# Layer norms tile by tile, small side operands in PSUM, and some row statistics on ScalarE in the opening of a gated cross-attention and feed-forward kernel

### What does this kernel compute?

```python
def fake_quant(x, scale, zp):                 # uint8 grid
    q = jnp.clip(jnp.round(x / s + z), 0, 255); return (q - z) * s
def _quant_act(x2d, reorder_index, 128):      # fp8 by blocks of 16, last 128 columns coded twice
    xr = (x2d / g)[:, reorder_index]
    normal, q1 = _fp8_block_qdq(xr[:, :n]), _fp8_block_qdq(outl)
    q2 = _fp8_block_qdq(outl - q1)
# w_gate, w_up: 2752 x 1024, w_down: 1024 x 2752, each coded as int4 by blocks of 16
x = x + tanh(g_xattn) * matmul(fake_quant(layernorm(x)), fake_quant(ctx))   # 2 x (512x1024 @ 1024x1024)
h = silu(A @ Wg.T * g) * (A @ Wu.T * g)       # A = _quant_act(layernorm(x))
x = x + tanh(g_ffn) * (_quant_act(h) @ Wd.T * gm)
```

### What was edited?

- The norm of x and the norm of x1 are taken for one tile at a time, by operations on 128x1 columns with the other factors as per-partition scalars, where they were taken for groups of 2 or 4 tiles by operations on 128x2 and 128x4.
- The block maxima of x1's normed tiles (`bmx`) and the intermediate of the twice-coded columns (`fold_u`) are in PSUM. The first addition of the fold is a new call on GpSimd (`small_a`).
- The scales of weight pieces that VectorE brings back are read from PSUM; GpSimd brings back pieces 1, 3, 4, 7 (before: 0, 2, 3, 6, 7).
- Sum and squares of x for tiles 6 and 7 are taken by ScalarE (`sum_x`, `square_x`), two context tiles (9 and 12) are coded by VectorE.
- All five lists of calls have a new order, that of the 16 opening products too.

```diff
-OPENING = (("U", 0), ("P", 0), ("P", 1), ("U", 1), ("U", 2), ("U", 3), ("P", 2), ("P", 3),
-           ("P", 4), ("U", 4), ("U", 5), ("P", 5), ("U", 6), ("P", 6), ("P", 7), ("U", 7))
+OPENING = (("U", 0), ("P", 0), ("P", 1), ("U", 1), ("U", 2), ("P", 2), ("U", 3), ("U", 4),
+           ("P", 3), ("U", 5), ("P", 4), ("P", 5), ("P", 6), ("U", 6), ("U", 7), ("P", 7))
-POOL_BACK = (0, 2, 3, 6, 7,)
+POOL_BACK = (1, 3, 4, 7)
+STATS_ACT = (6, 7)
+STATS_DVE = (0, 1, 2, 3, 4, 5)
-        bmx = h_in[:, 0, 2 * H:2 * H + NT * NBA].rearrange("p (t b) -> p t b", t=NT)
+        a_coef = h_in[:, 0, 2 * H:2 * H + NT * NBA].rearrange("p (t b) -> p t b", t=NT)
+        fold_u = tb[2][:, 0:2 * SELECT]
+        bmx = tb[3][:, 4 * NBA:8 * NBA].rearrange("p (s b) -> p s b", s=4)
...
+            def small_a(q):
+                t = 2 * q
+                pool.wait_ge(a_scaled, t + 2)
+                pool.wait_ge(ro_ready, t + 2)
...
+                pool.tensor_tensor(ro_h[:, :, :], ro_a[:, t % 4:t % 4 + 2, :], xn_all[:, t:t + 2, H - SELECT:H], ALU.add)\
+                    .then_inc(small_ready, 1)
...
+            def sum_x(t):
...
+                act.activation(xn_all[:, 0, :], x_all[:, t, :], ACT.Identity, accum_out=x_sum[:, t, 0:1]).then_inc(x_summed, 1)
+            def square_x(t):
...
+                act.activation(xn_all[:, 1, :], x_all[:, t, :], ACT.Square, bias=n_mean[:, t:t + 1], accum_out=x_sq[:, t:t + 1])\
+                    .then_inc(x_squared, 1)
...
-            def layernorm(n, ts, mul, add=None):
-                r, m = rstd[:, ts], ln_mul[:, ts]
-                dve.wait_ge(sqrt_done[n], 1)
-                step(dve.tensor_tensor(r, sq[:, ts], sq[:, ts], ALU.mult))
-                step(dve.tensor_tensor(r, r, ve[:, ts], ALU.add))
+            def layernorm(n, t, mul, add=None):
+                r, m, root = rstd[:, t:t + 1], ln_mul[:, t:t + 1], sq[:, t:t + 1]
+                dve.wait_ge(sqrt_done[t], n)
+                step(dve.tensor_scalar(r, root, root, ve[:, t:t + 1], ALU.mult, ALU.add))
                 step(dve.reciprocal(r, r))
-                step(dve.scalar_tensor_tensor(out=m, in0=r, scalar=mul, in1=sq[:, ts], op0=ALU.mult, op1=ALU.mult))
+                step(dve.tensor_scalar(m, r, mul, root, ALU.mult, ALU.mult))
                 if add is None:
-                    dve.tensor_tensor(ln_add[:, ts], m, n_mean[:, ts], ALU.mult).then_inc(ln_ready[n], 1)
+                    dve.tensor_scalar(ln_add[:, t:t + 1], m, n_mean[:, t:t + 1], None, ALU.mult).then_inc(ln_ready[t], 1)
...
-                step(dve.tensor_scalar(a_scale[:, t, :], bmx[:, t, :], 1.0 / FP8_MAX, a_low[:, t:t + 1], ALU.mult, ALU.max))
-                dve.reciprocal(bmx[:, t, :], a_scale[:, t, :]).then_inc(coef_ready, 1)
+                step(dve.tensor_scalar(a_scale[:, t, :], bmx[:, t % 4, :], 1.0 / FP8_MAX, a_low[:, t:t + 1], ALU.mult, ALU.max))
+                dve.reciprocal(a_coef[:, t, :], a_scale[:, t, :]).then_inc(coef_ready, 1)
...
-                step(dve.tensor_tensor(ro_h[:, :, :], ro_a[:, t % 4:t % 4 + 2, :], xn_all[:, t:t + 2, H - SELECT:H], ALU.add))
...
-                dve.tensor_tensor(blocks(small), blocks(small), spread(coef), ALU.mult).then_inc(fold_begun, 1)
+                dve.tensor_tensor(blocks(fold_u), blocks(small), spread(coef), ALU.mult).then_inc(fold_begun, 1)
...
-                step(dve.scalar_tensor_tensor(out=small, in0=mg, scalar=MAGIC_FLOOR, in1=small, op0=ALU.max, op1=ALU.add))
+                step(dve.scalar_tensor_tensor(out=fold_u, in0=mg, scalar=MAGIC_FLOOR, in1=fold_u, op0=ALU.max, op1=ALU.add))
```

More of the change, by code:

```diff
@@ L197, in gated_block @@
         prm_ready = sem("prm_ready")
-        var_ready = [sem(f"var_ready{i}") for i in range(5)]
-        sqrt_done = [sem(f"sqrt_done{i}") for i in range(5)]
-        ln_ready = [sem(f"ln_ready{i}") for i in range(5)]
+        var_ready = [sem(f"var_ready{i}") for i in range(NT)]
+        sqrt_done = [sem(f"sqrt_done{i}") for i in range(NT)]
+        ln_ready = [sem(f"ln_ready{i}") for i in range(NT)]
         x_coded = [sem(f"x_coded{i}") for i in range(2)]
@@ L214, in gated_block @@
         stats_done = sem("stats_done")
+        x_summed = sem("x_summed")
+        x_mean = sem("x_mean")
+        x_squared = sem("x_squared")
         x1_ready = sem("x1_ready")
@@ L512, in _ @@
             store_x1(3)
+            order_columns(slice(2, 4))
             store_x1(4)
@@ L515, in _ @@
             turn_piece(0)
+            store_x1(5)
+            order_columns(slice(4, 6))
             load_piece(5)
             turn_piece(1)
-            store_x1(5)
-            order_columns(slice(2, 6))
+            store_x1(6)
+            load_piece(6)
             turn_piece(2)
-            load_piece(6)
+            store_x1(7)
+            order_columns(slice(6, 8))
             turn_piece(3)
@@ L764, in _ @@
             scale(1, buf(1))
-            back_open(0)
             scale(2, buf(2))
+            lo_open(0)
             start_pool(0)
-            lo_open(0)
+            back_open(1)
+            scale(3, buf(3))
             lo_open(1)
@@ L790, in _ @@
             scale_a(3)
+            small_a(1)
             start_pool(4)
@@ L793, in _ @@
             lo_a(2)
+            scale_a(4)
             lo_a(3)
-            scale_a(4)
             scale_a(5)
+            small_a(2)
             start_pool(6)
@@ L801, in _ @@
             scale_a(6)
+            scale_a(7)
+            small_a(3)
             scale(7, buf(7))
-            scale_a(7)
             back_open(7)
-            scale(8, buf(8))
-            lo_open(7)
             lo_a(6)
             lo_a(7)
+            lo_open(7)
+            scale(8, buf(8))
             scale(9, buf(9))
+            scale(10, buf(10))
             lo_open(8)
-            scale(10, buf(10))
             lo_open(9)
@@ L901, in square_x1, with norm @@
                     .then_inc(x1_squared, 1)
-            def norm(n, t):
-                act.wait_ge(ln_ready[n], 1)
-                act.wait_ge(x1_set, n - 1)
+            def norm(t):
+                act.wait_ge(ln_ready[t], 2)
+                act.wait_ge(x1_set, t // 2 + 1)
                 if t >= 2:
                     act.wait_ge(ctx_coded[t - 2], 3 if t < 6 else 2)
+                else:
+                    act.wait_ge(x_summed, len(STATS_ACT))
+                    act.wait_ge(x_squared, len(STATS_ACT))
                 act.activation(xn_all[:, t, :], x_all[:, t, :], ACT.Identity, bias=ln_add[:, t:t + 1],
@@ L990, in _ @@
             code_ctx(5)
+            root(1, 0)
             code_ctx(6)
-            root(0, slice(0, 4))
             code_ctx(7)
             code_ctx(8)
-            code_x(0, 0)
+            quantise_x(0)
             col_out(0)
-            code_ctx(9)
+            root(1, 1)
             aT_out(0)
             code_ctx(10)
-            code_x(0, 1)
             code_ctx(11)
-            code_ctx(12)
+            code_x(1)
+            root(1, 2)
+            code_ctx(13)
+            code_ctx(14)
@@ L1003, in _ @@
             aT_out(1)
-            code_ctx(13)
-            code_x(0, 2)
-            code_ctx(14)
+            code_x(2)
+            quantise_x(2)
+            root(1, 3)
             code_ctx(15)
-            code_x(0, 3)
+            sum_x(6)
+            code_x(3)
+            aT_out(2)
+            quantise_x(3)
+            root(1, 4)
+            col_out(1)
+            aT_out(3)
+            code_x(4)
             square_x1(0)
-            root(1, slice(4, 8))
-            quantise_x(3)
@@ L1012, in _ @@
-            aT_out(2)
+            quantise_x(4)
+            sum_x(7)
+            square_x(6)
+            root(1, 5)
             square_x1(1)
[L1014 to L1020, removed]
+            root(2, 0)
+            aT_out(4)
+            square_x(7)
+            root(1, 6)
+            code_x(5)
+            norm(0)
+            root(1, 7)
+            code_x(6)
@@ L1021, in _ @@
             quantise_x(5)
             round_w(0, buf(0))
[L1023 to L1026, removed]
+            quantise_x(6)
+            code_x(7)
             aT_out(5)
-            square_x1(2)
+            root(2, 1)
+            round_w(1, buf(1))
+            hi_open(0)
+            keep_outliers(0)
             aT_out(6)
[L1030 to L1033, removed]
+            whole_w(1)
@@ L1034, in _ @@
+            norm(1)
             aT_out(7)
             magic_a(0)
+            round_w(2, buf(2))
             hi_open(1)
             keep_outliers(1)
+            round_w(3, buf(3))
+            square_x1(2)
+            whole_w(3)
+            hi_open(2)
+            magic_a(1)
             square_x1(3)
+            root(2, 2)
             square_x1(4)
-            round_w(2, buf(2))
-            whole_w(2)
-            magic_a(1)
             square_x1(5)
-            hi_open(2)
-            round_w(3, buf(3))
@@ L1046, in _ @@
-            whole_w(3)
-            root(3, slice(2, 6))
             round_w(4, buf(4))
```

(188 more changed lines are left out.)

219 lines of the change are left out of this document (116 added, 103 removed).

### Where does the old version spend its time?

One profiled execution on the slowest core, in us unless ns is written; L12 is line 12 of the kernel. 1 busy time (PEld: TensorE's weight loads), 2 busy tenths in 40 slices (PEclk: granted clock), 3 DMA queues, 4 the chain that ended last, 5 costly groups with the idle time before them and its releaser, 6 DMA issues.

```text
span 803.1 us, 10357 instructions
## 1 busy us (share of the span) xinstructions
PE 732.5 (91%) x3472; PEld 333.7 (42%) x3472; DVE 560.2 (70%) x951; ACT 303.0 (38%) x386; POOL 342.5 (43%) x204
## 2 busy tenths in 40 slices
PE   2488317999999999999999999999999999999998
PEld 0134113455444444444444444444444444444443
DVE  3569999994565757565757575756989888988700
ACT  4679575443242525243434343431322222231300
POOL 3426878686484747574858575740000000000000
PEclk9999757999999999999999999999999999999999
DMA  8842767449388889979797979774267463645310
GB/s 307 323 157 89 173 132 190 89 110 211 102 178 197 180 201 182 219 173 227 150 240 160 223 169 238 163 175 160 55 149 215 136 185 100 164 132 122 99 51 26
DMA packets 228884, 131.56 MB, mean 164 GB/s; under 512 B 201712, under 2 KB 212976, under 8 KB 227824
## 3 DMA queue, kind: packets, MB, share of 16 engines
q1 hardware_dynamic: 228848, 131.12, 66.1%
HBM read 61.88 MB, written 19.66 MB: 102 GB/s over the span
## 4 chain that ended last, share of the span: by engine, by line
PE 78%; DVE 15%; DMA 2%; issue 2%; ACT 1%; SPq 1%; POOL 0%; DVEq 0%; ACTq 0%
PE acc L1308 49%; PE acc L1375 28%; DVE big L1578 2%; DMA big<-in_ctx_dram 2%; PE acc L1250 1%; DVE tb L1506 1%; DVE h_in L1524 1%; DVE big L1478 1%; DVE h_in L1532 1%; DVE ln_mul L1435 1%; DVE wbuf_all L1611 1%; DMA mid<-big 1%; DVE ro_h L1600 1%; DVE w_inv L1512 1%; SPq L346 0%
## 5 line engine op out<-in xcount | busy, mean ns | idle before, releaser
L1308 PE MATMUL acc<-mid 128*128 128x512 f16 x1920 | 416.0, 380 | 0.5 <-DMA mid<-big 0.5
L1308 PEld LDWEIGHTS acc<-mid 128*128 128x128 f16 x1920 | 187.7, 98 | 227.5 <-issue 1.8
L1375 PE MATMUL acc<-big,mid 128*128 128x512 f16 x1040 | 224.6, 380 | 0.0
L1375 PEld LDWEIGHTS acc<-big,mid 128*128 128x128 f16 x1040 | 101.6, 98 | 122.9
L820 POOL TENSOR_TENSOR h_in<-wbuf_all,h_in 128x1024 f16<-128x1024 f32 (+1 forms) x56 | 114.4, 2043 | 86.2 <-ACT h_in L1129 86.1
L714 POOL TENSOR_TENSOR wbuf_all<-wbuf_all,w_inv 128x1024 f32<-128x1024 f32 (+1 forms) x67 | 126.1, 1887 | 47.0 <-DVE w_inv L1512 46.9
L1506 DVE TENSOR_REDUCE tb<-wbuf_all 128x64 f32<-128x1024 f32 (+1 forms) x67 | 78.9, 1178 | 45.0 <-DMA wbuf_all<-in_L_ffn_w_gate_dram 22.7
L916 ACT ACTIVATE wbuf_all<-wbuf_all 128x1024 f32<-128x1024 f32 (+1 forms) x67 | 68.1, 1016 | 92.4 <-POOL wbuf_all L714 92.4
L1620 DVE SCALAR_TENSOR_TENSOR h_out<-acc,silu 128x256 f32<-128x256 f32 (+1 forms) x88 | 36.2, 411 | 85.2 <-ACT silu L976 50.9
L1129 ACT ACTIVATE h_in<-wbuf_all 128x1024 f16<-128x1024 f32 (+1 forms) x56 | 56.9, 1016 | 102.1 <-DVE wbuf_all L1518 102.1
L1518 DVE SCALAR_TENSOR_TENSOR wbuf_all<-wbuf_all,tb 128x1024 f32<-128x1024 f32 (+1 forms) x56 | 65.1, 1163 | 3.4 <-ACT wbuf_all L916 3.1
(11 more groups left out here) (148 smaller groups left out, 585.6 us busy)
## 6 DMA issues: line engine op xcount, KB each, us to landing
h_in<-h_d SPq DMA_DIRECT2D x8, 1376.0 KB, 6.9
wbuf_all<-in_L_ffn_w_gate_dram SPq DMA_DIRECT2D x21, 512.0 KB, 4.1
wbuf_all<-in_L_ffn_w_up_dram SPq DMA_DIRECT2D x21, 512.0 KB, 4.3
h_d<-h_out SPq DMA_DIRECT2D x80, 128.0 KB, 3.5
big<-in_ctx_dram SPq DMA_DIRECT2D x16, 512.0 KB, 8.7
wbuf_all<-in_L_ffn_w_down_dram SPq DMA_DIRECT2D x16, 512.0 KB, 4.3
big<-in_x_dram SPq DMA_DIRECT2D x8, 512.0 KB, 9.4
x_d<-big SPq DMA_DIRECT2D x8, 512.0 KB, 3.0
```

The costliest lines, as they stand in the source:

```text
L1308: last = pe.matmul(acc[m % 4][:, 0:cols], a_t[:, s, left, k, :], w[:, right, k, 0:cols], start=(k == 0 and left == 0 and right == 0), stop ...
L1375: last = pe.matmul(acc[2 * i + hf][:], left[:, k - ks.start, :], right[:, k, hf * MW:(hf + 1) * MW], start=(k == 0 and left is hi and righ ...
```

### What were the times without the change?

| | before |
|---|---|
| median of 3 runs | 805.05 us |
| profiled execution, its time / its span | 804.9 / 803.1 us |
| TensorE busy | 732.5 us (91%) |
| VectorE busy | 560.2 us (70%) |
| ScalarE busy | 303.0 us (38%) |
| GpSimd busy | 342.5 us (43%) |
| VectorE busy, each 10 us from 60 to 180 us | 9.68 9.68 9.76 9.66 9.86 9.55 9.72 9.21 9.66 9.48 9.76 9.52 |
| TensorE busy, the same stretches | 9.13 8.49 6.87 0.00 0.00 1.76 7.38 8.28 10.00 10.00 10.00 10.00 |
| TensorE granted clock, the same stretches | 1.00 1.00 1.00 0.60 0.50 0.50 0.84 0.68 1.00 1.00 1.00 1.00 |

### What was predicted before the run?

VectorE was taken to bound the stretch from 60 to 180 us; about 22 us off less added work left about 12 us net, some 60% reaching TensorE, about 7.5 us: 797.5 us predicted, range 790.5 to 803 us.

### Faster or slower?

Change in run time: -1.5%.

The changed kernel takes 792.73 us (median of 4 runs, 791.74 to 793.53), the kernel before 805.12 us in the same session: 12.4 us less, ratio 0.9845 with a 95% interval of 0.9828 to 0.9862. The profiled execution spans 790.7 us for 803.1 us.

What follows compares the result with a forecast made beforehand.

Steps and rivals of the forecast that it cites:

- VectorE bounds the stretch; the kernel shortens by as much as the start and tile 6 come earlier.: VectorE full from 60 to 180 us, TensorE full after tile 6 at 184 us; the gain equals how much both come earlier.
- Small operations wait while GpSimd works.: On VectorE: maxima, norm operations and fold lose time beside GpSimd; with the fold's first addition moved, about 22 us come off.
- at least halve: The fold's first rounding on VectorE, 1167 ns, should at least halve, saving 2.4 us over four.
- PSUM maxima save 8 x 0.63 = 5.0 us.: VectorE's 128x64 scaling takes 854 ns with both sides in SBUF, 224 ns reading PSUM: 5.0 us saved over eight.
- an added cost: One more weight piece brought back by VectorE, adding 1.5 us.
- 7.5 us in all: The part of VectorE's net shortening by tile 6 that was to reach TensorE: about 7.5 us.
- about 12 us: VectorE's net shortening by tile 6: about 22 us off, less added x1 norms 5, x norms 3, weight piece 1.5 us.
- only some 60%: Share of VectorE's net saving reaching TensorE; two more x1 additions precede the first fold, GpSimd and DMA turns lie between.
- ScalarE also gets four x statistics, and later norms hold the attention back.: ScalarE, busy 9 of 10 us from 50 to 80 us, makes x1 late: about 808 us; chance of slower 0.08.

### Why was the prediction right, and where it fell short?

**Main cause.** VectorE operations waited for GpSimd, and the change gives them operands with which they don't. With the PSUM places and the 128x1 norms alone put into the kernel before, in its old order, it took 795.9 us for 804.9 us, 8.9 us less, which is 72% of the gain. With the PSUM places put back to SBUF alone, the changed kernel took 803.0 us for 792.7 us (10.3 us, an upper value, as is said below). The rival, that the new order of calls made the gain by itself, falls: with its norms but without the PSUM places the new order gained 1.8 us, at most some 3.6 us if all of the wait of one product of the fold is taken out (1.8 us), which the kernel before did not have. On top of the operand changes it is worth about 3.5 us.

**"VectorE bounds the stretch; the kernel shortens by as much as the start and tile 6 come earlier."** The first half is right; by the second half the kernel would have gained less than it did. The first product starts 7.9 us earlier and tile 6 was never waited for. The kernel gained 4.5 us more than that, nearly all behind the start: TensorE's waits there shrink from 4.8 us (4.3 for the P weights, 0.45 for tile 6) to 1.8 us (for tile 1), and the first three products save 1.2 us. The forecast named the waits and gave them no term.

**"Small operations wait while GpSimd works."** Right, and the trace of before shows to what they wait: three norm operations of 128x4, 1.64 to 1.88 us long, end within 0.03 us of the end of GpSimd's operation. The cures all worked on the operations themselves: 128x64 scaling from 854 to 284 ns, norm product from 1737 to 214 ns, the fold's first rounding from 1167 to 412 ns (which was to "at least halve").

**"PSUM maxima save 8 x 0.63 = 5.0 us."** On VectorE they save 8 x 0.57 = 4.6 us against the kernel before; for the kernel nothing that could be measured: with the maxima alone back in SBUF the changed kernel took 792.8 us. There their scaling is held only 0.3 us on average (588 for 284 ns). A second reason may be that GpSimd, busy 43.0 of 44 us between 80 and 124 us, is the engine that ends TensorE's idle time; that is not shown.

**What the prediction had no term for.** The returned weight pieces. It named neither their 1659 ns before nor that their scale moves to PSUM, where they take 1215 ns; it counted them only as an added cost. With that place alone back in SBUF the changed kernel took 795.9 us, 3.2 us more. With the fold's place alone back it took 796.8 us, 4.1 us more, which is an upper value: one product of the fold had two SBUF inputs there that it had not before (876 for 422 ns). The single places sum to 7.3 us and all three together cost 10.3 us, a gap that the intervals leave hardly clear. With all three back that product of the fold had two SBUF inputs too, and TensorE waited 8.5 us behind the start of its first product, for 1.8 us in the changed kernel.

**The size that missed: 7.5 us in all for 12.4 us.** VectorE was to be "about 12 us" shorter and "only some 60%" of that was to reach TensorE, because of two more x1 additions, GpSimd and the DMA turns. For the start this came out close, 7.5 us forecast and 7.9 us measured. That is in part luck, as the weight pieces were not in the sum and the maxima in it were worth nothing. What was mis-sized is the rest: the waits and products behind the start, taken as unchanged, gave 4.2 us. VectorE's busy time from 60 to 180 us fell by 14.9 us, but the two windows hold different work, so no exact share of it can be given. That more came through than the discount allowed fits with GpSimd having itself waited for VectorE (17.9 us from 60 to 180 us before, 10.6 us after). In the kernel before with the operand changes alone, GpSimd was busy 41.1 of 44 us between 80 and 124 us, for 36.4 us: a faster VectorE fed it earlier. The new order fills it too, with 43.0 us even where the PSUM places are left out.

**"ScalarE also gets four x statistics, and later norms hold the attention back."** That way did not open. With the statistics of two tiles back on VectorE the kernel took 795.5 us, 2.7 us more: tile 5 of x was turned 2.2 us later, and ScalarE waited for VectorE's variances. The step had looked at ScalarE's busy share and not at which engine the norm of a tile waited for.

**What stays open.** The operand changes in the old order give 8.9 us, and the rest of the change about 3.5 us more. Most of that can be the statistics on ScalarE (2.7 us in the new order); the fold's first addition on GpSimd, the two context tiles on VectorE, the split of the weight pieces and the order of the products were not tried one by one. The 1.2 us of the first three products go with TensorE's granted clock, and no run sets that apart.

GpSimd pays too. The Trainium skill (SBUF — State Buffer, "🔬 SBUF: two separate sides") calls the pair of ports that both engines use an exclusive lock, so that whoever comes second waits. Here GpSimd's calls at line 740 take 2245 ns before and 2136 ns after (line 762), which agrees in sign; its share of the gain was not measured apart.

### What carries over to other kernels?

If GpSimd is busy with long SBUF operations, look for short VectorE operations whose mean is many times their shortest, and compare their ends with GpSimd's ends: each costs what is left of GpSimd's operation, whatever its size. One of two tensor operands moved to PSUM, or a factor taken as a per-partition scalar on a single column, took that wait away here without moving any work; merging several tiles' small norms into one wider operation had made it worse. When such waits go ahead of a full engine, sum up not only how much earlier it starts but also each wait of it behind the start (here 7.9 and 3.0 us). And check each place by itself: of three places of the same kind two were worth 3 to 4 us and one nothing.

### What did the runs show of the hardware that was not expected?

- A VectorE product of 128x4 elements in SBUF took up to 1.88 us beside GpSimd and 0.17 us without it; the reciprocal of the same 128x4 column took 0.18 us beside the same GpSimd. In the changed kernel with its block maxima back in SBUF, the reciprocal of 128x64 from SBUF to SBUF took 552 to 554 ns in all eight of its calls, while the 128x64 scaling ahead of it took 254 to 1218 ns.
- A scaling with one SBUF tensor, the other factors constants or per-partition scalars, waited at 128x64 (up to 2.24 us in the kernel before), at 128x4 (0.86 us, its end at 90.41 us and GpSimd's at 90.38 us) and at 128x2 (0.47 us, 134.59 and 134.56 us), and not at 128x1 (means of 0.14 to 0.27 us in the changed kernel). The Trainium skill (VectorE: DVE Perf Modes, "Mode 2×_2P — use both read ports for one tensor") says that a `tensor_scalar` from SBUF to SBUF can use both read ports if its outermost count above one is even, or odd and the same on both sides. That agrees: 254 ns when alone with two SBUF sides for 284 ns with a PSUM source, and no wait at 128x1, which has no count above one. No run here has an odd count above one.
- The first product cost 7.08 us when it started at 113.4 us and 6.10 us when it started at 121.3 us. The mean granted clock over it was 0.75 and 0.87 of full speed, where 0.50 is the lower of TensorE's two levels (1.2 of 2.4 GHz); it was 0.50 over the warm-up in both kernels. With the weight scales alone back in SBUF the product started at 116.55 us, at a granted clock of 1.00, and took 5.34 us.
